# Attention-free depooling layer with a routed expert layer: table products, gates and turned rows placed elsewhere in the instruction order

**Profiler page.** How to read it: one execution, slowest core, us unless ns; L and a number is a source line. 1 busy time by engine, 2 the same in 40 slices (tenths; PEclk the granted TensorE clock), 3 DMA queues, 4 the chain that set the end, 5 groups by cost and what they waited for, 6 DMA issues and landing times. The chain is left out here.

```text
span 762.2 us, 11518 instructions
## 1 busy us (share of the span) xinstructions
PE 703.8 (92%) x3696; PEld 602.9 (79%) x3697; DVE 433.5 (57%) x945; ACT 300.2 (39%) x647; POOL 345.6 (45%) x328
## 2 busy tenths in 40 slices
PE   4999787696999999999999999999999999999994
PEld 3555565595988998898889978988899889889874
DVE  6355876853464644655647446547464556465472
ACT  5336676631352333423513333335133424342360
POOL 4000134665623663065746631746656227557452
PEclk9989898599999999999999999999999999999998
DMA  8300053562214222042142222231422133121110
GB/s 305 134 1 1 31 209 115 186 202 80 76 28 150 93 84 49 15 152 99 53 166 96 81 39 102 71 113 46 164 90 78 30 132 112 45 41 38 56 33 27
DMA packets 39127, 69.01 MB, mean 91 GB/s; under 512 B 13229, under 2 KB 26420, under 8 KB 38044
## 3 DMA queue, kind: packets, MB, share of 16 engines
q1 hardware_dynamic: 24508, 40.07, 14.9%
q0 software_dynamic: 13200, 28.10, 13.2%
q10 hardware_dynamic: 1360, 0.27, 0.2%
HBM read 53.13 MB, written 23.59 MB: 101 GB/s over the span
## 5 line engine op out<-in xcount | busy, mean ns | idle before, releaser
L856 ACT ACTIVATE sg<-ps 128x384 f32<-128x384 f32 (+3 forms) x160 | 83.7, 523 | 337.5 <-PE ps L1060 337.5
L1091 PE MATMUL ps<-w_use,act_h 128*128 128x512 f32 (+1 forms) x536 | 193.6, 401 | 5.6 <-DVE part L1515 4.1
L1494 DVE TENSOR_TENSOR hm<-sg,ps 128x384 f32<-128x384 f32 (+3 forms) x160 | 94.7, 594 | 173.9 <-ACT sg L856 150.1
L649 POOL DMA_INDIRECT out_dram<-part,put x80 | 81.8, 1022 | 239.2 <-DVE part L1515 229.9
L1093 PE MATMUL ps<-w_use,act_l 128*128 128x256 f32 (+1 forms) x536 | 152.0, 284 | 0.0
L1058 PE MATMUL ps<-xl_short,w_use 128*128 128x384 f32 (+2 forms) x384 | 128.1, 334 | 7.9 <-DVE hm L1494 5.1
L1059 PE MATMUL ps<-xh_short,w_use 128*128 128x384 f32 (+2 forms) x384 | 127.0, 331 | 0.0
L1060 PE MATMUL ps<-xh_short,w_use 128*128 128x384 f32 (+2 forms) x384 | 126.8, 330 | 0.0
L1091 PEld LDWEIGHTS ps<-w_use,act_h 128*128 128x128 f32 (+1 forms) x536 | 100.6, 188 | 30.9 <-DVE part L1515 4.3
L1482 DVE TENSOR_TENSOR act_l<-hm,act_h 128x384 fp32r<-128x384 f32 (+3 forms) x160 | 117.0, 731 | 2.2
L1058 PE MATMUL ps<-xl_long,w_use 128*128 128x512 f32 x256 | 101.5, 396 | 1.8 <-PEq L1109 1.8
(11 more groups left out here) (225 smaller groups left out, 862.7 us busy)
## 6 DMA issues: line engine op xcount, KB each, us to landing
stage_up<-in_L_ffn_W_dram SPq DMA_DIRECT2D x34, 512.0 KB, 5.2
stage_down<-in_L_ffn_W_dram SPq DMA_DIRECT2D x14, 512.0 KB, 4.9
xs<-in_x_dram SPq DMA_DIRECT2D x4, 1024.0 KB, 12.1
out_dram<-xs SPq DMA_DIRECT2D x4, 1024.0 KB, 5.9
token_rows<-hn SPq DMA_DIRECT2D x4, 1024.0 KB, 6.0
rows<-token_rows,take POOLq DMA_INDIRECT x83, 2.8
part<-out_dram,put POOLq DMA_INDIRECT x80, 2.8
out_dram<-part,put POOLq DMA_INDIRECT x80, 2.4
```

The source lines that it names most:

```text
L649: pool.indirect_dma_start(out_rows, bass.IndirectOffsetOnAxis(ap=put[:, at_col:at_col + 1], axis=0), part[c][:, t, :], None, bounds_check= ...
L856: act.activation(sg[f % 2][:, 0:n], p_g[f % 2][:, 0:n], ACT.Silu).then_inc(sg_ready, 1)
L1091: pe.matmul(p_y[t % 2][0:m, :], act_h[:, f, ts], w2_use[:, f, :, :].rearrange("p h d -> p (h d)"), start=(f == 0), stop=False)
L1494: dve.tensor_tensor(hm[f % 2][:, 0:n], sg[f % 2][:, 0:n], p_u[f % 2][:, 0:n], ALU.mult)\
```

**Old kernel.**

- time, median of 3: 763.71 us (762.87 to 764.78)
- profiled execution, its own time: 763.89 us
- its span: 762.2 us
- TensorE (PE) busy: 703.8 us (92%)
- VectorE (DVE) busy: 433.5 us (57%)
- ScalarE (ACT) busy: 300.2 us (39%)
- GpSimd (POOL) busy: 345.6 us (45%)
- mean granted TensorE clock: 0.966

**Computes.**

```python
x = x + depool(layernorm(x), ctx)          # (4, 1024, 256); W_in is 256x256
xf = layernorm(x).reshape(T, D)            # T = 4096 tokens, D = 256
logits = clip(xf @ Wr)                     # E = 8 experts
top_v, top_i = top_k(logits, 2)
top_p = softmax(top_v)
pos = position of the token in its expert's queue      # a running count over all tokens
kept = pos < cap                           # cap = 1280
xe[expert, pos] = xf[token]
h  = silu(xe @ W1) * (xe @ W3)             # F = 1024
ye = h @ W2
out[token] += top_p * kept * ye[expert, pos]
```

**Modification.**

`offsets` is issued one pair later and `tabulate` one pair later, both behind one more `attend`. In the first expert the last `tabulate` moves from ahead of the third slice of `hidden` to ahead of the second; on VectorE `weigh_gates` moves ahead of the loop and `read_table` from the fourth step to the second. Turned rows are signalled by halves (k = 0, 1), and TensorE waits for the high and the low half one at a time in the first slice of `hidden`; to that end the product high x high comes before high x low.

```diff
@@ gpsimd
-            pool.wait_ge(xt_done[FIRST], 1)
+            pool.wait_ge(xt_done[FIRST], KD)
@@ scalar
             def high_rows(e, c):
                 n = CHUNKS[c][1]
-                act.wait_ge(xt_done[c], e + 1)
                 for k in range(KD):
+                    act.wait_ge(xt_done[c], KD * e + k + 1)
                     act.activation(xh[c][:, k, 0:n], p_xt[k][:, 0:n], ACT.Copy).then_inc(xh_ready[c], 1)
@@ tensor
                 attend(g)
+                if b and m == 3:
+                    offsets(b - 1)
                 if g + 2 < G:
                     turn(g + 2)
                 if g + 1 < B:
                     depool(g + 1)
                     count(g + 1)
-                if b and m == 2:
-                    offsets(b - 1)
-                if b >= 2 and m == 0:
+                if b >= 2 and m == 1:
                     tabulate(b - 2)
@@ turn_rows
                     for t in range(CHUNKS[c][1] // P):
                         mm = pe.transpose(p_xt[k][:, t * P:(t + 1) * P], rows[c][:, t, k * P:(k + 1) * P], idn)
-                mm.then_inc(xt_done[c], 1)
+                    mm.then_inc(xt_done[c], 1)
@@ expert loop
-                def three(o, a, b, first, last):
+                def three(o, a, b, first, last, wait_high, wait_low):
 
                     (ah, al), (bh, bl) = a, b
-                    pe.matmul(o, ah, bl, start=first, stop=False)
-                    pe.matmul(o, ah, bh, start=False, stop=False)
+                    wait_high()
+                    pe.matmul(o, ah, bh, start=first, stop=False)
+                    wait_low()
+                    pe.matmul(o, ah, bl, start=False, stop=False)
                     return pe.matmul(o, al, bh, start=False, stop=last)
 
+                def nothing():
+                    pass
+
                 def hidden(c, n):
-                    split_rows(e, c)
                     for f in range(KF):
-                        if c == FIRST and f == 2:
+                        if c == FIRST and f == 1:
                             with pe.If(e < 1):
                                 tabulate(B - 1)
...
                             for k in range(KD):
+                                fresh = f == 0 and v == 0
                                 mm = three(o[:, 0:n], (w13_use[:, f, 0, v, k, :], w13_use[:, f, 1, v, k, :]),
-                                           (xh[c][:, k, 0:n], xl[c][:, k, 0:n]), k == 0, k == KD - 1)
+                                           (xh[c][:, k, 0:n], xl[c][:, k, 0:n]), k == 0, k == KD - 1,
+                                           (lambda: pe.wait_ge(xh_ready[c], KD * e + k + 1)) if fresh else nothing,
+                                           (lambda: pe.wait_ge(xl_ready[c], KD * e + k + 1)) if fresh else nothing)
@@ vector
+            weigh_gates()
             with dve.Fori(0, E) as e:
...
                 def hidden(c, n):
                     for f in range(KF):
-                        if c == FIRST and f in (1, 3):
+                        if c == FIRST and f == 1:
                             with dve.If(e < 1):
-                                {1: weigh_gates, 3: read_table}[f]()
+                                read_table()
```

**Effect.** The edit saved 0.72% of the run time.

The changed kernel takes 756.83 us (median of 5, 754.50 to 760.11), the kernel before on the same chip 763.71 us (762.19 to 764.78). The ratio is 0.9928, 95% interval 0.9901 to 0.9956. It is faster, by 0.7%, half of the 1.5% that was forecast, and 756.83 us lies near the upper end of the range. (The ratio is worth 5.5 us and the medians differ by 6.9 us; 11.2 us were forecast.)

The account below looks back on a forecast made before the run. The expert loop was taken as bound by TensorE, so only the front and first expert could gain: 763.7 less about 8.5 and about 3.4 gives 751.8, stated as 752.5 us; range 749.5 to 757.5.

Parts of the forecast that it names:

- TensorE and VectorE take turns in waiting in the front: Front, before the expert loop: attend issued earlier removes nearly all of VectorE's 9.4 us in three waits; 8.5 to 9 us gained.
- GpSimd's chain (table, fetches, partial sums): First expert: table read two steps sooner ends GpSimd's 3.75 us wait; fetches and partial sums come about 3.4 us earlier.
- handing on rows by halves: Loop's start: about 1 us off TensorE's 1.8 us wait, parallel to GpSimd's chain, so counted as nothing.
- whatever is saved there shifts the rest of the run unchanged: Loop over the experts: savings in the front and first expert carry through to the end, with the rest unchanged.
- the way to the other side: Each of 20 passes: four waits stop TensorE running ahead, 0.6 us or more each, giving about 765 us; slower, chance 0.02.

**Why the prediction was right about the front and wrong about the total.**

The main cause of the measured outcome is the new order on TensorE in the front. With the offsets and the table products issued one pair later, and nothing else changed, the kernel took 755.16 us against 762.99 us on the same chip, ratio 0.9912 (0.9884 to 0.9940); the whole change took 756.83 us against 763.71 us, ratio 0.9928 (0.9901 to 0.9956). All of the rest of the change adds up to nothing that the times show: in the profiles it gives 2.5 us in the first expert, and 2.8 us are lost behind it, at the seven turns of the loop. Against the 11.2 us that were forecast the medians differ by 6.9 us; of the 4.3 us that are missing, the 2.8 us behind the first expert are the larger part as far as profiles and times can be set side by side, and most of the rest is a front that gave less in the times than in the profile.

- **That TensorE and VectorE take turns in waiting in the front, and that one attend ahead of the offsets and the table products ends this: right.** VectorE's waits for an attend fell from 9.4 to 2.3 us, and the first turned rows came at 136.22 instead of 145.93 us, 9.7 us where 8.5 to 9 us were forecast. As a term of the sum it was too large all the same: with the front's order changed alone the times gave 6.7 us by the ratio. The forecast read the old front from a single profile, and that front varies: with only the computing of the gates moved, which comes behind it, the first turned rows came at 141.54 us, 4.4 us before the profile that the forecast was read from.
- **That GpSimd's chain (table, fetches, partial sums) comes 3.4 us earlier in the first expert and TensorE passes that on: right in kind, somewhat large.** Counted from the first turned rows, the first fetch came 2.65 us earlier, since GpSimd still waited 1.52 us behind its last scatter. The first expert got shorter by 2.5 us in the changed kernel (89.41 to 86.92 us), and by 3.3 and 3.5 us in the profiles of the two kernels, told of below, that only fill up VectorE's loop again. TensorE's wait for the first additions stayed at 3.97 us (4.05 us before), because TensorE, too, came to it earlier.
- **That handing on rows by halves brings about 1 us locally and nothing at the end: right.** The wait at the loop's start fell from 1.83 to 0.29 us, and with the rows handed on whole the changed kernel took 757.33 us, where it took 756.83 us with halves.
- **That whatever is saved there shifts the rest of the run unchanged: wrong, and this is the step that failed.** From the first store of the first expert's last chunk to the last store the kernel took 518.74 us before and 521.51 us after. TensorE's wait for VectorE's first product behind each of the seven turns grew from 5.1 to 8.6 us in all. At each turn VectorE stood for 2.12 to 2.33 us with its operands ready, where it had stood for 1.58 to 1.80 us before. The forecast looked at what the moved code does and not at where it leaves the code behind it: with one of two branches gone, VectorE's program has 751 instead of 754 instructions. With three semaphore increments in the old branch's place in the changed kernel the wait was 5.0 us again, and the kernel took 753.39 us, ratio 0.9884 (0.9842 to 0.9927); with an empty branch there it was 5.3 us, and the time 752.74 us, ratio 0.9872 (0.9836 to 0.9908). That is close to the 752.5 us that were forecast for the change (the ratios alone give about 754.9 and 753.9 us). With the gates moved alone, in the old kernel, the wait was 9.1 us; with the gates back inside the loop but one branch fewer it was 9.0 us.
- **That four waits per pass might stop TensorE and cost 12 us, the way to the other side: did not happen.** In the changed kernel TensorE waited 0.3 us in all for a high or low half, once, at the loop's start. No run shows the 0.6 us that the forecast gave as the price of a pass.

How much the turns cost in the time is less sure than that they cost something. The intervals of the kernel with three increments and of the changed kernel overlap (0.9842 to 0.9927 and 0.9901 to 0.9956), and the two ran on different chips. What separates them is the profiles: the wait at the turns is 5.0 to 5.3 us in the four kernels whose VectorE program has 754 instructions and 8.6 to 9.1 us in the four with 751, and the part behind the first expert 518.24 to 519.57 us and 521.51 to 522.73 us, without an exception.

What stays open is how three instructions do it. The Trainium skill, "Runtime: NRT & Kernel Launch", section "Instruction fetch mechanics", says that a taken branch whose target lies outside the two pages of instructions at hand forces a fetch of the target's page before work goes on. A stop of 1.5 to 2.4 us at the loop's turn in all eight kernels, with nothing awaited, would fit that; no run here shows the pages, so this cause is argued and not shown. Nor does a run show whether it is the place of the loop's end or the length of its body that counts.

**What to carry to other kernels.**

Where two engines wait for each other in turns, put work that the waiting side already has inputs for ahead of the instruction that waits: moving the front's sums and table products behind one more attend was worth 6.7 of 763 us. The loop here restarts with a stop that three instructions in its body lengthened or shortened by about half a microsecond a turn, so an edit worth a few us ought to be read at the loop's turns as well as at its own place, and a few instructions on which nothing waits are a cheap trial. Compare stretches of the trace between fixed instructions rather than whole spans, as a single profiled execution may be the fastest of its kernel; and take the size of a gain from the times of several runs.

**What the hardware showed that was not expected.**

- At each turn of the loop VectorE stands still for 1.5 to 2.4 us with its operands ready (1.5 to 2.1 us in the kernels with 754 instructions, 2.1 to 2.4 us in those with 751), and three instructions more or less change TensorE's wait behind it by 0.5 us a turn.
- With the waits in the front TensorE's granted clock was lower. The windows from 75 to 125 us, before:

```profile
75.00:125.00 50.00, 40.08 (x219) 32.21 (x218) 38.03 (x137) 37.97 (x94) 16.57 (x15) 0.85 0.33 115
```

and in the changed kernel (the columns are the stretch, its us, the busy time and count of PE, PEld, DVE, ACT and POOL, the granted clock, DMA share and GB/s):

```profile
75.00:125.00 50.00, 41.38 (x258) 33.80 (x256) 44.25 (x168) 42.12 (x107) 18.59 (x16) 1.00 0.39 135
```

  Before, the granted clock had a mean of 0.85 there, that is, some of the time at the lower of its two levels (1.2 GHz), and full (2.4 GHz) after the change. The attend behind the table product opened with a pair of products of 1.16 us before and of 0.64 us after (118.52 us, above):

```profile
121.54 1.16 PE L983 MATMUL ps<-wiT,hT 128*128 128x273 f32 x2
```

  Part of the 4.7 us that VectorE lost in its longest wait was thus this clock. VectorE got 137 instructions done in this window before and 168 after. The profiles of the six kernels with the new order in the front have a granted clock of 0.90 to 1.00 in this window, and the two with the old order 0.85 and 0.83. From 125 to 145 us it is the other way, 0.57 to 0.66 against 0.76 and 0.74; TensorE's wait of 6.35 us lies there in the changed kernel.
- The times of the changed kernel go with the mean granted clock of the execution only in part: 752.7 us of span at 0.978, 755.0 and 755.7 us at 0.970, but 758.4 us at 0.969.
